# Row maxima of the shortest query tile for several heads at once, one phase earlier, in a fused patch-embedding, attention and soft-MoE kernel

## The edit

The 68-query tile leaves the loop over heads. Its scores for image b + 1 are written in the tail of step b, seven heads and then five, into the free PSUM bank SC + 3, behind a matmul that writes the causal mask there; DVE reduces each run with one `tensor_reduce`. This reads qst and kst of image b + 1 in the tail of step b, where before they were first read at the start of step b + 1. ACT issues the five loads of the image's second copy (three behind the value copies, two behind the second split) in place of SP. On DVE the chain that normalises the embedded patches (statistics, xhat) comes ahead of other work, and POOL computes its second reciprocal root behind the side columns. One embedding piece moves from the second phase to the first.

```diff
 QTILES = [(0, 68), (68, 128), (196, 128)]
+SHORT = QTILES[0][1]
+SHORT_HEADS = [(0, 7), (7, 12)]
 TTILES = [(0, TILE), (TILE, TILE), (2 * TILE, TXT)]
...
-EMBED_AT = [0, 1, 1, 3, 1, 0, 1, 0, 0, 2, 0, 4,
-            1, 1, 1, 0, 0, 0, 0, 0, 0, 0, 0, 0]
+EMBED_AT = [0, 1, 2, 3, 1, 0, 1, 0, 0, 2, 0, 4,
+            1, 1, 0, 0, 0, 0, 0, 0, 0, 0, 0, 0]
 EXPC = 295
...
             late = sb("late", [128, KEYS], F32, layers)
+            short_mask = sb("short_mask", [SHORT, SHORT + 1], BF16, layers)
             cos_t = sb("cos_t", [128, 2, T], F32, layers)
...
                     Signal(n, NH) for n in ("s_mm", "st_mm"))
+                short_mm, short_taken = (
+                    Signal(n, 2) for n in ("short_mm", "short_taken"))
                 mt_mm, qk_mm = (
...
                     return v.rearrange("(o d) -> o d", o=1)
+                def load_copy(engine, b, copy, inner=True, outer=True):
+                    at = b if isinstance(b, slice) else bass.ds(b, 1)
+                    xb = x[at].rearrange("o c (i r) w -> (o c) r i w", r=PATCH)
+                    top, rows, w0 = C * PATCH, xw[copy:2 * ROWS:2], 8 * copy
+                    if inner:
+                        for c in range(C):
+                            engine.dma_start(rows[c:top:C, :, 1:217], xb[c, :, :, w0:w0 + 216]).then_inc(x_in.sem, 16)
+                    if outer:
+                        engine.dma_start(rows[top:top + C, 1:GRID, 1:217],
+                                         xb[:, PATCH - 1, 0:GRID - 1, w0:w0 + 216]).then_inc(x_in.sem, 16)
+                        engine.dma_start(rows[top + C:top + 2 * C, 0:GRID - 1, 1:217],
+                                         xb[:, 0, 1:GRID, w0:w0 + 216]).then_inc(x_in.sem, 16)
...
                         x_in.wait(sp, b - 1)
-                        xb = x[one(b)].rearrange("o c (i r) w -> (o c) r i w", r=PATCH)
-                        top = C * PATCH
-                        for copy, c0, w0, wn_ in ((0, 1, 0, 216), (1, 1, 8, 216)):
-                            rows = xw[copy:2 * ROWS:2]
-                            for c in range(C):
-                                sp.dma_start(rows[c:top:C, :, c0:c0 + wn_], xb[c, :, :, w0:w0 + wn_]).then_inc(x_in.sem, 16)
-                            sp.dma_start(rows[top:top + C, 1:GRID, c0:c0 + wn_],
-                                         xb[:, PATCH - 1, 0:GRID - 1, w0:w0 + wn_]).then_inc(x_in.sem, 16)
-                            sp.dma_start(rows[top + C:top + 2 * C, 0:GRID - 1, c0:c0 + wn_],
-                                         xb[:, 0, 1:GRID, w0:w0 + wn_]).then_inc(x_in.sem, 16)
+                        load_copy(sp, b, 0)
+                        if b == 0:
+                            load_copy(sp, b, 1)
...
                             max_ready.wait(pe, b, h - 1)
-                        for q, bk, col in ((2, bank, 0), (0, bank + 1, 0), (1, bank + 1, QTILES[0][1] + 1)):
+                        if h == 1:
+                            short_taken.wait(pe, b)
+                        for q, bk in ((2, bank), (1, bank + 1)):
                             q0, nq = QTILES[q]
                             keys = q0 + nq + 1
-                            mm = pe.matmul(ps[0:nq, bk, col:col + keys], qst[i][0:MAX_ROW, h, q0:q0 + nq],
+                            mm = pe.matmul(ps[0:nq, bk, 0:keys], qst[i][0:MAX_ROW, h, q0:q0 + nq],
                                            kst[i][0:MAX_ROW, h, 0:keys], start=True, stop=True)
                         mm.then_inc(s_mm.sem, 1)
+                    def short_scores(b, i, run):
+                        if run == 0:
+                            stack_in.wait(pe, b)
+                            exp_ready.wait(pe, b - 1)
+                        else:
+                            short_taken.wait(pe, b, 1)
+                        lo, hi = SHORT_HEADS[run]
+                        keys = SHORT + 1
+                        pe.matmul(ps[0:SHORT, SC + 3, 0:(hi - lo) * keys].rearrange("p (h k) -> p h k", k=keys),
+                                  ident_b[0:SHORT, 0:SHORT], short_mask[:].unsqueeze(1).broadcast_to((SHORT, hi - lo, keys)),
+                                  start=True, stop=False, skip_group_check=True)
+                        for h in range(lo, hi):
+                            col = (h - lo) * keys
+                            mm = pe.matmul(ps[0:SHORT, SC + 3, col:col + keys], qst[i][0:MAX_ROW, h, 0:SHORT],
+                                           kst[i][0:MAX_ROW, h, 0:keys], start=False, stop=True, skip_group_check=True)
+                        mm.then_inc(short_mm.sem, 1)
...
                             todo = todo[EMBED_AT[NH + h]:]
-                            if front and h == 2:
+                            if front and h == 1:
                                 square_sums(b + 2)
...
                             turn((BK4, BK7), xhat).then_inc(xt_mm.sem, 1)
+                        if mid:
+                            short_scores(b + 1, 1 - i, 0)
...
                             project(0)
+                        if mid:
+                            short_scores(b + 1, 1 - i, 1)
                         if att:
...
                                ACT.Copy).then_inc(v_ready.sem, 1)
+                        if b > -3 and has(b + 3):
+                            x_in.wait(act, b + 2)
+                            sides_ready.wait(act, b + 2)
+                            load_copy(act, b + 3, 1, outer=False)
                         if moe:
...
                             split(b + 1, 1, p2_ready)
+                        if b > -3 and has(b + 3):
+                            load_copy(act, b + 3, 1, inner=False)
                         if moe:
...
                         dve.memset(late[:, 0:KEYS - 128], 0.0)
+                        dve.memset(short_mask[:, 0:1], 0.0)
+                        dve.tensor_copy(short_mask[:, 1:SHORT + 1], causal_f[0:SHORT, 0:SHORT])
                         dve.tensor_copy(late[:, KEYS - 128:KEYS], causal_f)
...
+                    def short_maxima(b, run):
+                        if run == 0:
+                            mpart_ready.wait(dve, b - 1)
+                        lo, hi = SHORT_HEADS[run]
+                        keys = SHORT + 1
+                        short_mm.wait(dve, b, run + 1)
+                        dve.tensor_reduce(negmax[0:SHORT, 0, lo:hi], ps[0:SHORT, SC + 3, 0:(hi - lo) * keys].rearrange(
+                            "p (h k) -> p h k", k=keys), AX.X, ALU.max, negate=True).then_inc(short_taken.sem, 1)
                     def heads_out(b, g):
...
                     def step(b, i):
-                        moe, att, front = has(b - 1), has(b), has(b + 2)
+                        moe, att, mid, front = has(b - 1), has(b), has(b + 1), has(b + 2)
                         for h in range(NH):
...
                                 bank = SC + 2 * (h % 2)
-                                if h == 0:
-                                    mpart_ready.wait(dve, b - 1)
                                 s_mm.wait(dve, b, h + 1)
-                                for q, bk, col in ((2, bank, 0), (0, bank + 1, 0), (1, bank + 1, QTILES[0][1] + 1)):
+                                for q, bk in ((2, bank), (1, bank + 1)):
                                     q0, nq = QTILES[q]
...
                                     last = dve.tensor_tensor_reduce(
-                                        out=ps[0:nq, bk, col:col + keys], in0=ps[0:nq, bk, col:col + keys],
+                                        out=ps[0:nq, bk, 0:keys], in0=ps[0:nq, bk, 0:keys],
                                         in1=late[0:nq, gone:gone + keys], scale=-1.0, scalar=-MASKED, op0=ALU.add, op1=ALU.min,
...
                                 ).then_inc(dmax_ready.sem, 1)
-                        if att:
-                            mt_mm.wait(dve, b, 2)
-                            max_in[1].wait(dve, b - 1)
-                            dve.tensor_copy(mt[1][:], ps[0:PARTS * NH // 2, BK5, :].bitcast(BF16)[:, 0:T]
-                                ).then_inc(mt_ready[1].sem, 1)
                         if front:
...
                                 ).then_inc(stat_ready.sem, 1)
+                        if att:
+                            mt_mm.wait(dve, b, 2)
+                            max_in[1].wait(dve, b - 1)
+                            dve.tensor_copy(mt[1][:], ps[0:PARTS * NH // 2, BK5, :].bitcast(BF16)[:, 0:T]
+                                ).then_inc(mt_ready[1].sem, 1)
                         if moe:
...
                                                          scalar=rstd1[:, t:t + 1], in1=hb[0:TILE], op0=ALU.mult, op1=ALU.add)
-                        if att:
-                            heads_out(b, 0)
                         if front:
...
                             norm_stats(h_new[i], bn, mv1).then_inc(ln1_ready.sem, 1)
+                        if att:
+                            heads_out(b, 0)
+                        if front:
```

(24 more changed lines are left out.)

## What the kernel has to compute

```python
h = tok(x)                                   # 196 tokens: layernorm of the shifted patches @ W + b
h = concat([h, txt], axis=1)                 # (64, 324, 192)
q, k, v = split((nscale * layernorm(h) + nbias) @ W_attn + b_attn)     # 12 heads of 16, rope on q and k
att = where(causal, q @ k.T / 4, -inf)
att = softmax(concat([sink, att], -1))[..., 1:]
h = h + ((att @ v) @ W_proj + b_proj) * rezero
xn = rmsnorm(layernorm(h)) * nw;  tok = l2(xn);  logits = l2(slots) * scale @ tok.T
y = gelu(softmax(logits, tokens) @ xn @ fc1 + b1) @ fc2 + b2           # per slot
out = h + softmax(logits, slots).T @ y
```

## Where the time went without the edit

| what | value |
|---|---|
| median of 3 runs | 2854.93 us (2848.45 to 2870.85) |
| the profiled execution's own time | 2856.69 us |
| its span | 2854.9 us |
| PE, busy | 2516.8 us (88%) |
| DVE, busy | 1854.3 us (65%) |
| ACT, busy | 1396.8 us (49%) |
| POOL (GpSimd), busy | 1018.3 us (36%) |
| granted TensorE clock, mean | 0.963 |

### Its profile

One profiled execution on the slowest core, in us unless ns is written; L12 is line 12 of the kernel. 1 busy time (PEld: TensorE's weight loads), 2 busy tenths in 40 slices (PEclk: granted clock), 3 DMA queues, 4 the chain that ended last, 5 costly groups with the idle time before them and its releaser, 6 DMA issues. The chain is left out here.

```text
span 2854.9 us, 73690 instructions
## 1 busy us (share of the span) xinstructions
PE 2516.8 (88%) x25454; PEld 1889.6 (66%) x25454; DVE 1854.3 (65%) x8085; ACT 1396.8 (49%) x3057; POOL 1018.3 (36%) x1891
## 2 busy tenths in 40 slices
PE   5699999999999999999999999999999997699955
PEld 4577777777777777777777677777777775355522
DVE  4477777777777777777777677777777775211133
ACT  1355555555555555555565556555555553111100
POOL 4344444444444444444444444444444441000000
PEclk8899999999999999999999999999999997799978
DMA  4333333333333333333333333333333331799988
GB/s 109 89 100 104 101 102 102 104 102 102 99 102 104 102 102 101 103 102 103 103 103 102 97 94 104 96 102 100 101 100 103 103 85 39 228 308 313 303 246 284
DMA packets 387358, 360.44 MB, mean 126 GB/s; under 512 B 38888, under 2 KB 352329, under 8 KB 386986
## 3 DMA queue, kind: packets, MB, share of 16 engines
q1 hardware_dynamic: 349618, 297.57, 38.4%
q10 hardware_dynamic: 37368, 58.15, 6.6%
HBM read 194.45 MB, written 40.30 MB: 82 GB/s over the span
## 5 line engine op out<-in xcount | busy, mean ns | idle before, releaser
L1060 DVE CUSTOM_DVE_ANT_0 ps<-ps,late 128x325 f32<-128x325 f32 (+2 forms) x2304 | 745.6, 394 | 5.3 <-PE ps L526 4.9
L775 ACT ACTIVATE prob<-ps 128x590 f32<-128x590 f32 x768 | 485.6, 659 | 211.5 <-PE ps L552 191.1
L486 PE MATMUL ps<-window_w,xp 120*98 120x193 f32 x2048 | 449.9, 332 | 6.1 <-DMA xp<-sides 6.1
L526 PE MATMUL ps<-kst,qst 99*128 99x325 bf16 (+2 forms) x2304 | 330.9, 253 | 81.4 <-DVE negmax L1060 79.6
L526 PEld LDWEIGHTS ps<-kst,qst 99*128 99x128 bf16 (+1 forms) x2304 | 187.0, 105 | 255.7 <-DVE negmax L1060 208.4
L1060 DVE DVE_READ_ACCUMULATOR2_ANT negmax<- 128x1 f32 (+1 forms) x2304 | 312.2, 135 | 0.0
L486 PEld LDWEIGHTS ps<-window_w,xp 120*98 120x98 f32 x2048 | 294.1, 166 | 9.5 <-issue 7.3
L729 PE MATMUL ps<-xt,wqk 97*128 97x324 f32 (+1 forms) x768 | 254.7, 455 | 1.7 <-ACT xt L775 1.7
L566 PE MATMUL ps<-prob,vaug 128*32 128x324 f32 (+2 forms) x4608 | 240.6, 342 | 0.0
L1266 POOL TENSOR_TENSOR rot<-by 128x324 f32<-128x324 f32 x64 | 56.1, 877 | 512.4 <-DVE by L1166 512.4
L545 PE MATMUL ps<-qst,kst 128*128 128x127 bf16 x768 | 173.5, 226 | 45.8 <-ACT prob L775 26.5
(11 more groups left out here) (235 smaller groups left out, 5758.7 us busy)
## 6 DMA issues: line engine op xcount, KB each, us to landing
xw<-in_x_dram SPq DMA_DIRECT2D x384, 189.0 KB
qst<-part SPq DMA_DIRECT2D x768, 60.8 KB
w<-in_L_ffn_fc_weight_dram ACTq DMA_DIRECT2D x32, 1152.0 KB, 10.2
kst<-part SPq DMA_DIRECT2D x384, 81.0 KB
w<-in_L_ffn_fc_weight_dram SPq DMA_DIRECT2D x32, 768.0 KB, 8.4
h_held<-h_new SPq DMA_DIRECT2D x64, 288.0 KB, 4.0
kst<-part SPq DMA_DIRECT2D x768, 20.2 KB
w<-in_L_ffn_fc_weight_dram SPq DMA_DIRECT2D x64, 192.0 KB, 10.7
```

The costliest lines, as they stand in the source:

```text
L486: mm = pe.matmul(ps[0:TILE, BK7, half * (D + 1):(half + 1) * (D + 1)], xp[:, q, TILE * half:TILE * (half + 1)], window_w[:, q, :], start=( ...
L526: mm = pe.matmul(ps[0:nq, bk, col:col + keys], qst[i][0:MAX_ROW, h, q0:q0 + nq], kst[i][0:MAX_ROW, h, 0:keys], start=True, stop=True)
L775: return nc.scalar.activation(out_, in_, f, **kw)
L1060: last = dve.tensor_tensor_reduce(out=ps[0:nq, bk, col:col + keys], in0=ps[0:nq, bk, col:col + keys], in1=late[0:nq, gone:gone + keys], sc ...
```

## Timing with the edit

The kernel now needs 11.6% more time.

| | before | after |
|---|---|---|
| median | 2855.37 us (4 runs, 2848.45 to 2870.85) | 3196.82 us (4 runs, 3179.65 to 3208.43) |
| span of the profiled execution | 2854.9 us | 3177.8 us |
| step of the pipeline, mean of 63 | 36.19 us | 41.19 us |
| second stage, from the last h1 store | 428.8 us | 427.6 us |

The change makes the kernel slower: ratio 1.1159, 95% interval 1.1111 to 1.1206. The mean step is the distance of the first and the last h1 store over 63: (2426.09 - 146.02) / 63 before, (2750.17 - 155.21) / 63 after. Nearly all of the loss lies in the pipeline: 63 x 5.0 = 315 of the 323 us by which the span grew.

The account below looks back on a forecast made before the run. PE bounds the pipeline, paced by a closed loop through SP's stacking transfers: 36.5 + 1.2 + 0.7 gives about 38.4 us a step, 2.8 more, near 175 us over 64 steps; forecast 3020 us, range 2880 to 3085.

Parts of the forecast that it names:

- What ScalarE lost to its image issues: Rival in the experiments: ScalarE's image issues delay zt and stored maxima, 59 and 57 us of PE's waits; no chance given.
- The closed loop: Pipeline step: h1 stores, image loads, stack, short scores, tail, h1 set the pace; PE's earlier gain only lengthens its wait.
- The added work: Tail of each step: two mask matmuls and two DVE reductions add an estimated 0.7 us a step.
- the length of the tail: End of each pipeline step: only the added work, 0.7 us, was counted as lengthening it.
- The sum: Pipeline step: 36.5 + 1.2 + 0.7, about 38.4 us against a typical 35.5, so 2.8 us more.

## Afterwards

### Why the prediction had the direction and the mechanism, and half the size

**The cause, forecast and found.** The main cause of the slowdown is that the short scores of the next image read the stacked q and k in the tail of the step, before SP's last stacking transfer has landed. The prediction said so, and placed the stack 28.9 us behind the h1 store that opens SP's list; the trace after shows 28.6 in the step read and 29.2 on the mean. PE waited there 61 times, 3.2 us each, 198 us in all. Three runs bind this wait to SP's list and to the early read. With SP freed of its image loads the kernel took 2852.6 us; with SP given both image copies again it took 3438.47 us; with the short tile back in the loop over heads, and all else of the change kept, 2788.45 us. What ScalarE lost to its image issues is no rival: the fastest of these kernels (2788.45 us) has these issues, and the slowest (3438.47 us) has none.

**The closed loop.** The prediction said that what PE gains earlier in the step only lengthens the wait. That held. The waits for row maxima fell from 79.6 to 24.8 us and those for xhat from 54.3 to 18.1, but in 59 of 62 steps the short scores began 2.2 to 2.4 us behind the start of SP's last stacking issue, however early PE had come to them.

**The added work.** The prediction's estimate was 0.7 us a step. At full clock, in the kernel whose wait was filled with matmuls without a use, the two runs of short scores took 0.56 us (1347.54 to 1348.10) and 0.31 (1350.44 to 1350.75), 0.9 in all. The tail as a whole, where PE ran it at full clock, took 10.06 us against 9.03 before, so 1.0 more. The size was nearly right.

**The step that failed: the length of the tail.** The sum took the tail as it was before plus the added work, so a step of about 38.4 us and 2.8 more than before. Two of its readings were off: the h1 stores of the step that it started from are 36.81 us apart (1303.47 to 1340.28), not 36.5, and the mean step before was 36.19, not 35.5. With these the same sum gives 38.7 us, 2.5 more. The step came to 41.19 us, 5.0 more. The missing term is PE's clock. In the step shown, PE stood still for 2.74 us and then worked at a granted clock of 0.50: the values took 2.20 us where they had taken 1.21, and the first projection 1.74 where it had taken 1.36. Over the pipeline PE spent 396 us at half clock, against 58 before. When 16 useless matmuls filled the wait, that fell to 96 us, the tail in the step shown from 11.6 to 10.1 us, and the kernel from 3196.82 to 3068.92 us, though it had more to compute. The Trainium skill, "TensorE: Matmul & The Clock Gate", section "HAM oscillation — how this bites in real kernels", describes a kernel whose PE falls back to the slow clock in each tile's wait for a DMA, so that every tile starts cold. The trace agrees: 61 waits for the stack, 3.2 us each, and 56 of 62 tails behind them in part at half clock; in the step shown the clock fell 0.3 us after the wait had ended. The prediction had the wait and left out its second price.

**What the clock cost, and what stays open.** Over the 62 steps with short scores, the sum can be set beside the trace. The stack let PE go on 29.16 us behind the h1 store, where the sum had 28.9. The tail then took 12.14 us, where the sum had 9.7 (9.0 as before and 0.7 of added work). At full clock it would have taken 10.06, so the clock cost 2.1 us a step, some 130 of the 341 us, and is by far the largest part of what the sum lacks. Filling the wait gave back 1.7 us of the tail, while the stack came 0.2 us later. What stays open is why SP's last stacking issue started anywhere from 26.3 to 28.8 us behind the h1 store in all but the last two of these steps.

**The rest of the change.** The prediction had no price for the other parts alone. ScalarE's image loads, the order on DVE and GpSimd and the moved embedding piece, without the short tile, make the kernel 2.9% faster (ratio 0.9714, 0.9665 to 0.9763), 1.07 us a step. The short tile, with its early read, then costs 408 us and turns it into a loss.

### What to carry to other kernels

Work moved a phase earlier also reads its inputs a phase earlier: look up in the timeline when the last transfer of those inputs is issued and landed, and when that queue's list begins, since a list that begins at the end of the step before closes a loop. A wait of PE of some microseconds is then to be priced twice, once for itself and once for the work behind it at half clock. Where one queue issues without a pause, count its issues: here those of the image and the stack took 0.6 to 0.8 us each, and five of them were worth 5.15 us a step, 324 us in 63 steps, where the whole change saved 103 us of VectorE's work.

### What the runs showed of the hardware

The time of an issue on SP hardly follows the size of the transfer: 0.66 us for one of 189 KB (1.98 us for three), 0.6 to 0.8 for the stacking transfers of 20 to 81 KB, 0.35 for an h1 store of 147 KB. So moving fewer bytes with as many issues would hardly shorten the list, though no run here tried it. The Trainium skill, "DMA: Bandwidth & Descriptors", section "Issuing engines are not separate DMA queues", says that issuing from several engines saves only the time on the sequencer, usually small beside the transfer. The first half fits: with five issues of the image handed back from ScalarE to SP the stack came 3.4 us later in the step, and the kernel took 3438.47 us in place of 3196.82. The second is no guide here: PE went on 2.3 us behind the start of the last stacking issue, so one issue of 0.6 to 0.8 us is no small part of that, and in one list the issues add up.

A granted clock of 0.50 can last: with two waits in a step (2.84 and 2.43 us, 8 us apart, in the kernel with all image loads on SP) it read 0.50 from 1335 to 1351 us, though PE was busy from 1342 on. With the single wait of the changed kernel it was back at 1.00 some 3.7 us behind the wait in one step and stayed low for 9 us in the step before. A wait of 0.67 us between busy stretches left it at 1.00. Waits between these sizes went either way: with SP's issues of one image copy gone, 16 waits for the stack lasted 1.0 to 1.8 us, and behind seven of them the clock fell to 0.50.
